# Head attention with one ring of three PSUM banks and spread maxima, and the first stage's second normalization on ScalarE

**Profiler page.** One profiled execution on the slowest core, in us unless ns is written; L12 is line 12 of the kernel. 1 busy time (PEld: TensorE's weight loads), 2 busy tenths in 40 slices (PEclk: granted clock), 3 DMA queues, 4 the chain that ended last, 5 costly groups with the idle time before them and its releaser, 6 DMA issues. The chain is left out here.

```text
span 1145.7 us, 15585 instructions
## 1 busy us (share of the span) xinstructions
PE 860.3 (75%) x5277; PEld 585.4 (51%) x5278; DVE 554.9 (48%) x1378; ACT 316.3 (28%) x431; POOL 198.3 (17%) x168
## 2 busy tenths in 40 slices
PE   5788779889789889764220999069999733999995
PEld 4455323434344343454220676047787623999995
DVE  3576667677567774334550111244874430444442
ACT  2132313445345446310000111023333202333330
POOL 0055640000000000000055000334410023111111
PEclk8677758999889999975555999688999766999998
DMA  5012546110110100360012352251100045111110
GB/s 192 1 37 74 190 146 248 57 40 19 57 57 4 54 1 16 129 272 0 1 42 78 119 169 80 66 184 37 38 1 1 1 142 219 41 51 52 52 50 15
DMA packets 59133, 86.90 MB, mean 76 GB/s; under 512 B 10307, under 2 KB 45641, under 8 KB 57287
## 3 DMA queue, kind: packets, MB, share of 16 engines
q1 hardware_dynamic: 49799, 69.29, 18.2%
q0 software_dynamic: 5456, 13.16, 3.5%
q10 hardware_dynamic: 3824, 3.70, 1.0%
HBM read 59.15 MB, written 29.13 MB: 77 GB/s over the span
## 5 line engine op out<-in xcount | busy, mean ns | idle before, releaser
L1038 DVE TENSOR_REDUCE REG<-PS 128x1 f32<-128x512 f32 (+3 forms) x304 | 190.0, 659 | 78.0 <-PE PS L1534 61.3
L810 ACT ACTIVATE REG<-PS 128x1024 f32<-128x1024 f32 (+1 forms) x192 | 145.7, 808 | 174.6 <-PE PS L1549 134.2
L1531 PE MATMUL PS<-XB,REG 96*128 96x512 bf16 (+3 forms) x384 | 121.1, 362 | 37.4 <-DVE REG L1038 28.8
L1531 PEld LDWEIGHTS PS<-XB,REG 96*128 96x128 bf16 x384 | 39.5, 103 | 126.9 <-DVE REG L1038 104.3
L1546 PE MATMUL PS<-REG,XB 99*128 99x512 bf16 (+3 forms) x384 | 95.4, 339 | 4.8 <-DMA REG<-REG 4.2
L1380 DVE TENSOR_SCALAR XF<-PS,XB 128x128 f32<-128x128 f32 x184 | 49.7, 343 | 99.9 <-PE PS L1889 99.9
L1889 PEld LDWEIGHTS PS<-XF,ROWS 128*128 128x128 f32 x736 | 87.1, 195 | 2.8 <-issue 1.7
L1889 PE MATMUL PS<-XF,ROWS 128*128 128x128 f32 x736 | 87.5, 278 | 1.1 <-ACT XF L900 1.1
L1897 PE MATMUL PS<-REG,XF 128*128 x368 | 83.3, 379 | 0.8 <-DVE XB L1392 0.8
L1559 PE MATMUL PS<-REG 128*32 128x512 f32 (+3 forms) x768 | 83.6, 508 | 0.0
L1897 PEld LDWEIGHTS PS<-REG,XF 128*128 128x128 f32 x368 | 68.1, 190 | 9.5 <-issue 1.2
(11 more groups left out here) (249 smaller groups left out, 1264.5 us busy)
## 6 DMA issues: line engine op xcount, KB each, us to landing
REG<-w_dram SPq DMA_DIRECT2D x16, 1024.0 KB, 11.5
qk_dram<-REG SPq DMA_DIRECT2D x48, 128.0 KB, 1.9
xs_dram<-REG SPq DMA_DIRECT2D x5, 1040.0 KB
REG<-w1e_dram SPq DMA_DIRECT2D x8, 512.0 KB, 3.5
REG<-w2e_dram SPq DMA_DIRECT2D x8, 512.0 KB, 3.6
REG<-qk_dram SPq DMA_DIRECT2D x8, 384.0 KB
XB<-qk_dram SPq DMA_DIRECT2D x8, 384.0 KB
XF<-xs_dram SPq DMA_DIRECT2D x23, 132.0 KB, 2.1
```

What stands on the lines that cost most here:

```text
L810: nc.scalar.activation(PB[:, k % 2, 2 * pair:2 * pair + 2, q0:CW], s_ps[pair][:, :, q0:CW], ACT.Exp, scale=0.25).then_inc(s_sfree, 1)
L1038: last = nc.vector.reduce_max(MXP[:, h0:h0 + nh, i, int(not masked)], src, AX.X)
L1531: last = nc.tensor.matmul(dst, QT[0:QROWS, n, h0 + h, i * P:(i + 1) * P], KT[0:QROWS, n, h0 + h, k0:k0 + w], start=True, stop=not masked)
```

**Old kernel.**

| | before |
|---|---|
| time, median of 3 | 1145.76 us |
| time of the profiled execution | 1147.55 us |
| its span | 1145.7 us |
| TensorE matmul busy | 860.3 us, 75% |
| VectorE busy | 554.9 us, 48% |
| ScalarE busy | 316.3 us, 28% |
| GpSimd busy | 198.3 us, 17% |
| maxima reductions, L1038 | 304 of 659 ns, 190.0 us |
| first stage | up to about 160 us |
| head attention | about 160 to 470 us |

**Task.**

```
x = x + xattn0(layernorm(x), ctx)            # 77 keys, one head of 256
u = layernorm(x)
h = u + mha(rmsnorm(u, g1))                  # q, k, v of 16 heads x 16, rope, causal softmax over 1024 keys
x = x + h + moe0(rmsnorm(h, g2))
x = x + xattn1(layernorm(x), ctx)
x = x + moe1(layernorm(x))
```

**Change tried.** In the head attention, the maxima's units, the transposed parts and the transposed results all take the next bank of one ring of three banks (0, 1 and 7), in one order that TensorE and VectorE share; one semaphore counts freed banks. The units are placed in 24 half stages of a step by a fixed list, some up to six half stages ahead of the step before. The last product with V of a step and its transposes move into the step after. The loops of both engines over the steps are unrolled. The plain normalized rows H, which were made in the first stage by VectorE, are made by GpSimd during step 3.

In the first stage the second normalization is done by ScalarE (scale and bias), with the bias made by VectorE; half of the rotation goes from GpSimd to VectorE; the orders of work on TensorE, VectorE, ScalarE and GpSimd change, and normed1 and its statistics run further ahead.

```diff
+class Ring:
+    def __init__(self, banks):
+        self.banks, self.entered = banks, 0
+    def enter(self):
+        n = self.entered % self.banks
+        self.entered += 1
+        return n
+    def reused(self):
+        return self.entered - self.banks
 def build_program(nc, x_in, ctxT_in, const_f_in, const_b_in, rope_in,
...
@@ -229,54 +246,47 @@
         NSTG = len(STAGES)
-        MSTG = NSTG - 3
         def q0_of(c, j):
             return max(0, P * (j - CT * c))
-        def share():
...
+        SLOTS_S = 2 * NSTG
+        UNIT_SLOT = (-6, -6, -4, -4, -4, -2, -1, -1, -1, 0, 1, 1, 2, 3, 4, 4, 5, 6, 6,
+                     7, 8, 9, 9, 9, 11, 11, 11, 12, 12, 13, 14, 14, 15, 15, 15, 16, 16, 17)
+        assert len(UNIT_SLOT) == NU
+        def units_at(s, x):
+            return ([(s + 1, u) for u in range(NU) if UNIT_SLOT[u] == x and s + 1 < NS]
+                    + [(s + 2, u) for u in range(NU) if UNIT_SLOT[u] == x - SLOTS_S and s + 2 < NS])
+        AHEAD = [u for u in range(NU) if UNIT_SLOT[u] < 0]
+        T_MAX, T_LO, T_HI = (9, 0), (6, 1), (1, 1)
+        entries = NU + 1
+        MAX_ENTRY = [entries]
+        entries += len(AHEAD)
+        for s_ in range(NS):
+            for x_ in range(SLOTS_S):
+                if (x_ // 2, x_ % 2) == T_MAX and s_ + 1 < NS:
+                    entries += 1
+                    MAX_ENTRY.append(entries)
+                entries += len(units_at(s_, x_))
+                entries += ((x_ // 2, x_ % 2) == T_LO) + ((x_ // 2, x_ % 2) == T_HI and s_ > 0)
+        RING_ENTRIES = entries + 1
         NLD = 2 * len(RUNS)
-        m_ps = [PS[:, n, :] for n in range(2)]
+        ring_ps = [PS[:, n, :] for n in (0, 1, 7)]
+        RB = len(ring_ps)
         s_ps = [PS[:, 2 + 2 * n:4 + 2 * n, :] for n in range(2)]
         y_ps = PS[:, 6, :]
-        t_ps = PS[:, 7, :]
         ld_qk = [sem(f"ld_qk{n}") for n in range(BUFS)]
-        (s_mx, s_mfree, s_mp, s_mpt, s_mt, s_mrow, s_sT, s_sfree, s_pvd, s_y, s_yev, s_yt, s_yn, s_vst) = (
-            sem("p2_" + n) for n in ("max_scores", "max_bank_free", "maxparts", "maxparts_T", "maxT",
-                                     "maxrows", "scoresT", "exp_done", "pv_done", "y", "y_evac", "y_T", "y_norm",
-                                     "v_staged"))
+        (s_mx, s_free, s_mp, s_mpt, s_mrow, s_sT, s_sfree, s_pvd, s_yev, s_yt, s_vst) = (
+            sem("p2_" + n) for n in ("max_scores", "ring_bank_free", "maxparts", "maxparts_T",
+                                     "maxrows", "scoresT", "exp_done", "pv_done", "y_evac", "y_T", "v_staged"))
         c3 = Carve(0, XB)
...
@@ -600,17 +610,17 @@
             def rstd2(c):
                 pool.wait_ge(s_var2, c + 1)
-                nc.gpsimd.tensor_tensor(R1S1, VE12, neg_half[:, 0:2 * CT], ALU.pow).then_inc(s_rstd2, 1)
+                nc.gpsimd.tensor_tensor(RSH[:, c], VE12, neg_half[:, 0:2 * CT], ALU.pow).then_inc(s_rstd2, 1)
             rotf = ROT.rearrange("p a b n -> p (a b n)")
             part = PARTB.rearrange("p n a b m -> p n (a b m)")
-            def rotate(c, a):
-                pool.wait_ge((s_rq, s_rt)[a], c + 1)
+            def rotate(c):
+                pool.wait_ge(s_rq, c + 1)
                 if c:
                     pool.wait_ge(s_lo, c)
-                nc.gpsimd.tensor_tensor(ROT[:, a, 0, :], RT[:, 0, a], RT[:, 1, a], ALU.subtract).then_inc(s_rot, 1)
-                nc.gpsimd.tensor_tensor(ROT[:, a, 1, :], RT[:, 2, a], RT[:, 3, a], ALU.add).then_inc(s_rot, 1)
+                nc.gpsimd.tensor_tensor(ROT[:, 0, 0, :], RT[:, 0, 0], RT[:, 1, 0], ALU.subtract).then_inc(s_rot, 1)
+                nc.gpsimd.tensor_tensor(ROT[:, 0, 1, :], RT[:, 2, 0], RT[:, 3, 0], ALU.add).then_inc(s_rot, 1)
             def res(c):
                 pool.wait_ge(s_hi, c + 1)
...
-            rstd(0)
-            rstd(1)
+            for c in range(NCH - 1):
+                rstd(c)
             for c in range(NCH):
+                rstd2(c)
                 if c > 1:
                     lo(c - 2)
-                rstd2(c)
-                if c:
-                    rotate(c - 1, 0)
-                    rotate(c - 1, 1)
-                if c + 2 < NCH:
-                    rstd(c + 2)
+                if c:
+                    rotate(c - 1)
+                if c + 3 < NCH:
+                    rstd(c + 3)
                 if c:
                     res(c - 1)
             lo(NCH - 2)
-            for a in range(2):
-                rotate(NCH - 1, a)
+            rotate(NCH - 1)
             res(NCH - 1)
             lo(NCH - 1)
...
@@ -654,8 +662,12 @@
                 if s == BUFS:
                     chain(nc.gpsimd.memset(FILL, 0.0))
                     nc.gpsimd.memset(FILL[:, :, 2 * D:RW], 1.0).then_inc(s_zero, 1)
+                    for t in range(NT):
+                        last = nc.gpsimd.tensor_scalar(H[:, t, :], X[:, t, :], MVH[:, t // CT, t % CT, 0:1],
+                                                       RSH[:, t // CT, t % CT:t % CT + 1], ALU.subtract, ALU.mult)
+                    last.then_inc(s_zero, 1)
                 if s >= BUFS:
-                    pool.wait_ge(s_y, 2 * (s - BUFS + 1))
+                    pool.wait_ge(s_pvd, NSTG * (s - BUFS + 1) + 1 + FIRST)
                 stage_v(s, s % BUFS)
...
@@ -777,18 +789,26 @@
                 if c:
                     act.wait_ge(s_st[1], 16 * 4 * c)
                 nc.scalar.activation(part[:, 1], rotf, ACT.Copy).then_inc(s_mid, 1)
+            def normed2(c):
+                act.wait_ge(s_nb, 2 * c + 2)
+                if c:
+                    act.wait_ge(s_uT, c)
+                for t in range(CT):
+                    last = nc.scalar.activation(U[:, t, :], X[:, c * CT + t, :], ACT.Identity, bias=TV[:, t:t + 1],
+                                                scale=RSH[:, c, CT + t:CT + t + 1])
+                last.then_inc(s_u, 1)
             evac_zT(0)
...
             for c in range(NCH):
+                normed2(c)
                 if c:
...
                 nc.scalar.activation(UT, uT_ps, ACT.Copy).then_inc(s_uTs, 1)
-                if c:
-                    hi(c - 1)
                 if c + 1 < NCH:
                     weights(c + 1)
                 if c + 2 < NCH:
...
@@ -957,13 +978,20 @@
             def rope_part(c, a):
                 dve.wait_ge(ld_tab, 16)
                 dve.wait_ge((s_q, s_k)[a], c + 1)
-                if c:
-                    dve.wait_ge(s_rot, 4 * (c - 1) + 2 * a + 2)
+                if c and a == 0:
+                    dve.wait_ge(s_rot, 4 * c)
                 cc = c % CPB
...
                 last.then_inc((s_rq, s_rt)[a], 1)
+            def rotate(c):
+                if c:
+                    dve.wait_ge(s_lo, c)
+                dve.wait_ge(s_rt, c + 1)
+                nc.vector.tensor_tensor(ROT[:, 1, 0, :], RT[:, 0, 1], RT[:, 1, 1], ALU.subtract).then_inc(s_rot, 1)
+                nc.vector.tensor_tensor(ROT[:, 1, 1, :], RT[:, 2, 1], RT[:, 3, 1], ALU.add).then_inc(s_rot, 1)
             def add_heads(c):
                 dve.wait_ge(s_p, c + 1)
                 chain(nc.vector.reciprocal(RRS, RSUM))
@@ -977,27 +1005,20 @@
                     last = nc.vector.bn_stats(ST[:, t, :], X[:, c * CT + t, :])
                 chain(last)
                 for t in range(CT):
-                    last = nc.vector.bn_aggr(MV[:, t, :], ST[:, t, :])
+                    last = nc.vector.bn_aggr(MVH[:, c, t, :], ST[:, t, :])
                 chain(last)
-                nc.vector.tensor_scalar(VE1, MV[:, :, 1], LN_EPS, None, ALU.add)
-                nc.vector.tensor_scalar(VE2, MV[:, :, 1], 1.0 + RMS_EPS, LN_EPS * RMS_EPS, ALU.mult, ALU.add).then_inc(s_var2, 1)
-            def normed2(c):
+                nc.vector.tensor_scalar(VE1, MVH[:, c, :, 1], LN_EPS, None, ALU.add)
+                nc.vector.tensor_scalar(VE2, MVH[:, c, :, 1], 1.0 + RMS_EPS, LN_EPS * RMS_EPS, ALU.mult, ALU.add).then_inc(s_var2, 1)
+            def shift2(c):
                 dve.wait_ge(s_rstd2, c + 1)
                 if c:
-                    dve.wait_ge(s_uT, c)
...
+                    dve.wait_ge(s_u, c)
+                nc.vector.scalar_tensor_tensor(out=TV, in0=MVH[:, c, :, 0], scalar=-1.0, in1=RSH[:, c, CT:2 * CT],
+                                               op0=ALU.mult, op1=ALU.mult).then_inc(s_nb, 1)
             stats1(0)
             normed1(0)
...
@@ -1008,39 +1029,44 @@
                 nc.vector.tensor_scalar(wqk[:, k], wqk[:, k], g1c[:, k:k + 1], None, ALU.mult)
                 last = nc.vector.tensor_scalar(wv[:, k], wv[:, k], g1c[:, k:k + 1], None, ALU.mult)
             last.then_inc(pre_w, 1)
+            normed1(1)
+            stats1(2)
+            maxima(0)
             dve.wait_ge(pre_k, KC + 1)
             dve.wait_ge(ld_w, 16 * 4)
             nc.vector.tensor_tensor(V0, PS[0:LK, 5:7, 0:D], bv0[0:LK, :].unsqueeze(1).to_broadcast([LK, B, D]), ALU.add).then_inc(pre_w, 1)
-            maxima(0)
-            normed1(1)
```

(205 more changed lines are left out.)

39 lines of the change are left out of this document (removed).

**Predicted.** TensorE was taken as the attention's limit, and in the first stage as waiting for VectorE's second normalization. From 1145.8 us, 10 us off the first stage and 17 us net off the attention gave 1119 us, range 1102 to 1136.

**After the run.** Change in run time: -5.4%.

The changed kernel takes 1084.22 us (median, 1081.5 to 1088.54) against 1144.32 us for the kernel before, measured beside it: a ratio of 0.9462, 95% interval 0.9431 to 0.9492. That is 60 us faster, where 27 us were forecast. The profiled execution of the changed kernel took 1088.54 us, its span is 1086.7 us.

What follows compares the result with a forecast made beforehand.

Steps and rivals of the forecast that it cites:

- The waits in the attention: Head attention: TensorE waits 25.0 us in 41 short waits for maximum reductions; a third bank and even spread take about 16.
- the loop's turn: Head attention: one more TensorE wait of 5.7 us, taken for the loop's turn; unrolling removes it, for 5 us.
- 17 us net: Head attention: about 16 us of reduction waits and 5 us of turn gained, less 4 us of new wait.
- some us of clock either way: Whole kernel: the granted clock may move the time by some us in either direction; no size given.
- the move of the second normalization to ScalarE: First stage: four operations per chunk go from 1211 ns to about 0.4 us each; about 10 us less over the stage.
- The new wait: Head attention: the earlier transpose of the maxima's parts waits near 0.6 us for each of seven heads, 4 us.
- the 0.3 us of the forecast: First stage: 0.3 us subtracted in each chunk's path, in 4.8 - 1.6 - 0.3 = 2.9 us lost per chunk.
- The rival with a slower kernel: Both stages: plain rows stretch reductions, the ring stalls TensorE, the first stage gains nothing; about 1160 us, slower 0.05.

**Why the forecast had the direction right and less than half of the size.**

**Main cause.** The third bank, which the maxima's units now share with the transposes, is the largest part. With the changed kernel cut to a ring of two banks, the stretch of the attention between the maxima of the first and the last step goes from 231.7 to 266.7 us and the kernel takes 1124.3 us in place of 1084.2. That is 40 us of time, 35.0 us in the stretch. The kernel before had two banks for the maxima and one more for the transposes alone, so this cut goes below what it had; but the way from the other end gives the same picture. Unrolling the loops in the kernel before, and nothing else, took 12.9 us from the stretch (277.5 to 264.6 us) and 9.8 us of its time. From there to the changed kernel with the old list of places it is 22.3 us (264.6 to 242.3 us), for the shared ring together with the last product with V moved into the step after, and the new list brings the last 10.6 us (242.3 to 231.7 us). That the last product moved was not tried alone; with two banks it was moved as well, and a steady step took 37.5 us against 36.5 us in the unrolled kernel before, so no gain of the move showed there. Ahead of the attention the first stage lost 20.9 us, and the stretch behind it took 7.5 us more in the profile, with the same work at a clock of 0.81 in place of 0.82.

**The waits in the attention were read rightly, and priced too low.** The forecast said that 16 of TensorE's 25 us of waits for reductions would go, and the loop's turn, a wait of 5.7 us. The waits for reductions went from 25.6 to 0.4 us, and the turn went. But the forecast took the listed waits for the whole price and put TensorE's busy time at no change, and this is the step that failed. In the attention up to the last step's maxima TensorE's idle time fell by 25.3 us, where 17 us net were forecast, and its busy time for the same matmuls by 20.5 us. In the first stage the idle time fell by 9.1 us, where 10 us were forecast, and the busy time by 11.8 us. So 32.3 us of the gain stand in a term that the forecast held at nothing but some us of clock either way. That 9.1 us stand near the 10 us in the first stage is partly luck, as the forecast put nearly all of it on the move of the second normalization to ScalarE, which proved the smaller part.

Two things make a wait dearer than it is listed. First, matmuls behind a wait overlap less: with two banks a step at full clock had 3.0 us more of listed waits, mostly short, and was 4.77 us longer, while one matmul of 512 columns took the same time (385 against 382 ns). Second, a long wait is paid again in clock: four waits of 5.7 us, put into the changed kernel where it has none, lengthened the steps by 8.3 to 8.9 us each, with the clock at 0.88 to 0.92 there and at 1.00 ahead of them. In the kernel before, the step with the loop's turn took 44.2 us against 37.3 us for the step ahead of it. How much of the 11.8 us in the first stage is the clock's, which was 0.73 and then 0.85 there, no run shows.

The Trainium skill, in "TensorE: Matmul & The Clock Gate", section "HAM oscillation — how this bites in real kernels", says that waits between bursts of matmuls drop the array to the slow clock, so that each next burst starts cold. The added waits agree: behind the second of them the granted clock was 0.50 from 300 to 305 us, 0.91 in the 5 us after, and 1.00 from 310 us on.

**The new wait was forecast, at less than half of its size.** The transpose of the maxima's parts now stands right behind the last reduction and six small operations; 0.6 us a step were forecast, 4 us in all. It is 1.3 us in each of the seven steps, 9.4 us in all, where the kernel before waited 0.4 us in one of them; the wait for the maxima of step 0, ahead of these, went from 2.2 to 3.8 us. The six operations of 0.2 us follow one another at 0.22 us, one on the result of the other, and 1.3 us pass from the first to the end of the last; nothing of TensorE's stands there to fill it.

**The first stage gained twice what was forecast, and mostly not by the part that was named.** The forecast gave 10 us to the second normalization on ScalarE: four operations of 1211 ns on VectorE would become four of 0.4 us. With that normalization alone put back on VectorE the kernel takes 1088.4 us, and the first stage is 4 to 7 us longer, not 10. With TensorE's order there put back alone the kernel takes 1092.5 us and the first stage is 2.5 to 5 us longer. If the two add, about 9 us or more of the 20.9 are left for VectorE's order, the split rotation and the statistics made ahead, which were not taken apart, so the cause of this part stays open. The forecast also read the wait too small: its 15.0 us come from rows that begin at 60 us, and the first chunk's 7.1 us lie ahead of them. Over the whole stage TensorE waited 22.1 us in four for this normalization; in the changed kernel it waits 2.9 us for it and 6.0 us in five for the products of the rotation that VectorE makes. The four operations on ScalarE took 2.08 us together, against 1.6 us in the forecast, but the small one that stays on VectorE ahead of them was not the 0.3 us of the forecast but 3.48 us in two of four chunks. The timeline of the changed kernel (start in us, length, engine, operation) shows why:

```profile
73.92 4.07 POOL L633 TENSOR_TENSOR REG<-REG 128x2048 bf16<-128x2048 f32 x1
74.53 3.48 DVE L1020 SCALAR_TENSOR_TENSOR SM<-MVH,RSH 128x4 f32<-128x4 f32 x1
77.93 2.47 DVE L985 TENSOR_TENSOR REG<-PS,REG 128x512 f32<-128x512 f32 x4
78.04 2.08 ACT L798 ACTIVATE REG<-ROWS,SM,RSH 128x256 f32<-128x256 f32 x4 [4.65 <-DVE SM L1020]
```

The operation on four elements per partition takes 3.48 us and ends with GpSimd's subtraction that began 0.6 us ahead of it; ScalarE waits for it. The forecast had taken the 1211 ns of the old normalization for the same cause, and this bears it out, but it did not see that the operation which stayed would meet the same subtraction.

**The rival with a slower kernel did not come.** It needed three things: that GpSimd's sixteen plain rows stretch the reductions, that TensorE stalls 3 to 4 us a step in the ring, and that the first stage gains nothing. The plain rows took 1222 ns each on GpSimd and ran from 145 to 164 us, beside the first step and not in step 3, as GpSimd was ahead. The reductions beside them, which read PSUM, kept their length: 683 ns for 512 columns, as later in steps without them. TensorE waited 1.3 us in a steady step, and the first stage became shorter.

**What to carry to other kernels.**

Price a wait of the engine that sets the pace at more than its listed length: here 3.0 us of mostly short waits cost 4.8 us at full clock, and 5.7 us in one piece cost 8.6 us, so a change that removes waits brings back busy time too. Where a producer and a consumer alternate in two buffers and both are over 70% busy (here 87% and 74% in a step at full clock), try a third bank early, also one that another use holds for a small part of the time: a steady step took 37.5 us with two and 32.7 us with three. And when work leaves a contended engine, follow what stays on it: one operation of four elements kept most of the old delay.

**What the runs showed of the hardware.**

- Waits of 5.7 us brought the granted clock of a step of the attention to 0.88 to 0.92. In the changed kernel with two banks, with 35 waits of at most 0.8 us for the reductions and one of 1.3 us a step, it stayed at 1.00 in all steps but the first. In the unrolled kernel before, with waits of at most 1.1 us for the reductions, some steps had 1.00 and some 0.95; what parts these was not found.
- A VectorE operation on two SBUF inputs of 128x4 took 149 ns in one chunk and 3480 ns in another, where a GpSimd operation on SBUF was under way, and ended with it; reductions from PSUM kept their length beside GpSimd's work. The Trainium skill, "SBUF — State Buffer", section "SBUF: two separate sides", says of the ports that the two engines share that one instruction holds them to its end and the other blocks fully; the two durations agree.
- At the turn of TensorE's loop over three steps stood a wait of 5.7 us, which was gone with TensorE's and VectorE's loops unrolled. The Trainium skill, "Runtime: NRT & Kernel Launch", section "Instruction fetch mechanics", says that a taken branch can force a fetch before execution goes on; the trace shows the wait, and not what was fetched in it.
- Behind the attention the same instructions took 675.1 us before and 682.6 us after, and 675.7 to 681.6 us in the six experiments, with TensorE's busy time moving along (474.6 to 481.5 us): a stage in which nothing was changed can differ by 7.5 us between profiles. Whether the change had a part in it is not shown.
